# Linear attention of both streams in two PSUM banks of its own, stream 0's placed under the expert layers of stream 1

## The chip, the cores and the metric

The kernel runs on the 8 cores of one Trainium2 chip. Each core works on its own 2 of 16 sequences, and no core talks to another. The metric is the device time of the slowest core in microseconds. A core has TensorE (PE, matrix products into PSUM), VectorE (DVE), ScalarE (ACT), GpSimd (POOL, which here works on SBUF only) and SyncE (SP, which issues the transfers). Each engine runs one queue of instructions in the order in which they are written, and they meet through semaphores. PSUM has 8 banks of 128 x 512 float32.

## The reference

x is 16 x 256 x 128 in float32. Two transformer layers follow, each a mixer and an expert layer, each branch taken as `x = x + layernorm(branch(layernorm(x)))`.

- Layer 0: softmax attention with 16 heads of 64, then one shared expert and 8 experts of hidden size 256, of which a softmax router picks 2 per token.
- Layer 1: linear attention with 16 heads of 8, then a shared expert of size 128 and 16 experts of size 64, of which the router picks 2 per token inside the best 2 of 4 groups.

The linear attention is what the change moves:

```python
Q, K, V = ...                                   # x @ W.T, (B, L, 16, 8)
KV = einsum('blhd,blhe->blhde', K, V)
g = clip(sigmoid(x_heads @ gw.T), 1e-6, None)
log_c = clip(cumsum(log(g), axis=1), -30, 30)
Gc = exp(log_c) + 1e-6
R = silu(K @ sw.T)
S = cumsum(KV * R / Gc, axis=1) * Gc
out = einsum('blhd,blhde->blhe', Q, S) @ Wo.T
```

## The kernel before, in words

A core's two sequences are its two streams n = 0 and 1, with 256 tokens each in TT = 2 tiles t of 128. Everything stays in SBUF. Float32 products are made of three products of high and low parts (`product`, lines 115 to 119), so each activation that feeds one is split first: ScalarE writes the high part, VectorE or GpSimd subtracts it to get the low part.

Stages are numbered: (1, n) is the branch of the softmax attention of stream n, (2, n) of the layer 0 experts, (3, n) of the linear attention, (4, n) of the layer 1 experts. A stage ends with `branch_stats`, `add_branch`, `x_stats` and `make_y` on VectorE and `inverse_stds` on GpSimd (the power of -1/2), after which TensorE transposes y (`transpose_y`), ScalarE copies it (`yT_hi`) and VectorE makes the low part (`yT_lo`).

**Expert groups.** MOE lists 28 groups m. Groups 0 to 8 are layer 0 of stream 0, 9 to 17 layer 0 of stream 1, FIRST1 = 18 to 22 layer 1 of stream 0, SECOND1 = 23 to 27 layer 1 of stream 1. A group holds two experts of width 128 (the first of a layer 1 set only one). Its steps are `up(m)` on TensorE (12 products, two halves a and b), `silus(m)` on ScalarE from half a, `prod(m)` on VectorE from half b and the silu (for FIRST1 to SECOND1 + 2 ScalarE copies half b by `b_copy`, and GpSimd has `prod`), `gate_map(m)` on TensorE, which spreads the gates to the columns, `weigh(m)` on VectorE, `h_hi(m)` on ScalarE, `h_lo(m)` on GpSimd (in layer 1 behind its first two groups VectorE has half of it, `h_lo_half`), and `down(m)` on TensorE. `make_outT` on ScalarE reads the sum of the downs once a stage is through, and `transpose_back` turns it round.

**Linear attention.** `lin_project` (TensorE, 6 products) makes keys, queries, values and two gate rows of both tiles. `lin_exp`, `lin_log`, `lin_gate_exp` (ScalarE, for which another function table must be loaded than for silu) and `lin_gate_cost`, `lin_gate_open`, `lin_key_weights`, `lin_gate_sum`, `lin_weights` (VectorE) make the gates, the weighted keys kw and the queries qg, with `lin_cumulate` on TensorE between. `lin_outer` makes the products of keys and values, half the heads on VectorE and half on GpSimd; `lin_state` (TensorE, a product of 512 columns with a triangular matrix) makes the running sums; `lin_attend` (VectorE) multiplies them with the queries; `lin_sum` (TensorE, 8 products) sums over the key index; `lin_cross`, `lin_state0` and `lin_qT_copy` carry the state of the first tile to the second; `lin_oT_copy` and `lin_output` finish.

**Banks.** `misc` is half of bank 0 and is used by transposes, router and others one after another: `use_misc` makes each user wait for the last one's reader. Banks 1 to 3 are `ring3`, the ring of the up products. Banks 4 and 5 are `t_bank`, which hold attention transposes in layer 0. Bank 6 holds the down sums, bank 7 the gate maps. Stream 0's linear attention uses t_bank and stream 1's uses ring3, so `lin_project(1)` waits for the last product of layer 0 and `up(FIRST1)` waits for stream 1's last `lin_attend`.

**What sets the order.** Nothing plans it: the order of each engine is written out by hand as a list of calls (TensorE from line 653, ScalarE from 942, GpSimd from 1110, VectorE from 1509).

## Time and profile before

| | |
|---|---|
| time, median of 3 runs | 226.69 us (226.36 to 226.9) |
| time of the profiled execution | 226.65 us |
| its span, slowest core | 224.6 us |
| spans of the 8 cores | 221.8 to 224.6 us |
| busy in the span: TensorE, VectorE, ScalarE, GpSimd | 180.0, 154.0, 133.2, 112.2 us |
| experts of layer 0, stream 1: first up to last down | 123.0 to 154.8 us |
| linear attention: projection of stream 0 to output of stream 1 | 143.0 to 182.7 us |
| weight transfers | in the first 85 us or so (40 equal slices of the DMA row) |

Times in the text count from the start of the span. The 2.05 us between the span and the time lie outside what the profile shows.

### The profile page before, as it was taken

Reading aid. Unit: us, or ns where it says so; the run is one execution under the profiler, and the core shown is the slowest. Engines: PE = TensorE matmul, PEld = TensorE weight load, DVE = VectorE, ACT = ScalarE, POOL = GpSimd, SP = SyncE. Lnnn points to the kernel's source line nnn. Section 1 sums busy time; section 2 is a strip of 40 time slices with the busy share of each in tenths; the row PEclk is TensorE's granted clock in tenths of the full one; section 3 lists DMA queues with packets and bytes.
Section 4 is the critical chain, followed back from the end, with each engine's and each line's share of the span. In section 5 each row is a group of like instructions: output and inputs, shape, how many; then the busy total and the mean of one; then the engine's idle time right before and its main releaser. Section 6 shows DMA issues by size and latency. Waiting matters only on the chain. (4 is left out here: it accounts for less than half of the span.)

```text
span 224.6 us, 4054 instructions; the slowest of 8 cores (221.8 to 224.6 us)
## 1 busy us (share of the span) xinstructions
PE 180.0 (80%) x1318; PEld 148.7 (66%) x1318; DVE 154.0 (69%) x444; ACT 133.2 (59%) x339; POOL 112.2 (50%) x148
## 2 busy tenths in 40 slices
PE   0169689999999889889889798978697983597980
PEld 0068566777876657568879797965294673497870
DVE  1277456555465885695968858678839759898983
ACT  2247699989999996947334444571021066387640
POOL 1066334977879763521554566463305126056761
PEclk9999999999999999969999999997979999679998
DMA  5961800123330330000000000000000000000001
GB/s 83 234 243 57 261 3 0 12 96 107 98 105 12 108 105 0 3 0 1 1 3 0 3 0 0 3 1 0 0 3 0 0 0 0 3 3 0 0 3 47
DMA packets 3700, 8.97 MB, mean 40 GB/s; under 512 B 352, under 2 KB 1504, under 8 KB 3680
## 3 DMA queue, kind: packets, MB, share of 16 engines
q1 hardware_dynamic: 3392, 8.39, 12.5%
q10 hardware_dynamic: 288, 0.33, 0.8%
q8 instruction: 11, 0.18, 0.3%
q14 instruction: 9, 0.07, 0.1%
HBM read 8.45 MB, written 0.26 MB: 39 GB/s over the span
## 5 line engine op out<-in xcount | busy, mean ns | idle before, releaser
L1095 POOL TENSOR_TENSOR hw_lo<-h,hw_hi 128x512 fp32r<-128x512 f32 (+1 forms) x28 | 31.7, 1143 | 31.1 <-ACT hw_hi L896 30.9
L1068 POOL TENSOR_SCALAR probs<-probs,inv_sum 128x256 f32<-128x256 f32 x64 | 30.5, 489 | 22.2 <-DVE inv_sum L1312 21.6
L833 ACT ACTIVATE probs<-bank,neg_max 128x256 f32<-128x256 f32 x64 | 31.1, 517 | 2.7 <-DVE neg_max L1307 2.6
L117 PE MATMUL bank<-yT_hi,up_hi 128*128 128x256 f32 x108 | 31.8, 294 | 0.0
L118 PE MATMUL bank<-yT_lo,up_hi 128*128 128x256 f32 x108 | 30.8, 286 | 0.0
L119 PE MATMUL bank<-yT_hi,up_lo 128*128 128x256 f32 x108 | 30.8, 285 | 0.0
L896 ACT ACTIVATE hw_hi<-h 128x512 fp32r<-128x512 f32 (+1 forms) x28 | 17.0, 620 | 15.1 <-DVE h L1457 15.1
L449 PE MATMUL bank<-const,probs 128*128 128x128 f32 x128 | 17.9, 276 | 4.5 <-POOL probs L1068 3.6
L117 PEld LDWEIGHTS bank<-yT_hi,up_hi 128*128 128x128 f32 x108 | 21.3, 197 | 0.0
L118 PEld LDWEIGHTS bank<-yT_lo,up_hi 128*128 128x128 f32 x108 | 21.2, 196 | 0.0
L119 PEld LDWEIGHTS bank<-yT_hi,up_lo 128*128 128x128 f32 x108 | 21.2, 196 | 0.0
L847 ACT ACTIVATE pT<-bank 128x512 f32<-128x512 f32 x32 | 20.7, 649 | 0.3 <-PE bank L449 0.3
L1307 DVE TENSOR_REDUCE neg_max<-bank 128x2 f32<-128x512 f32 x32 | 20.5, 682 | 0.5 <-PE bank L424 0.4
L1432 DVE TENSOR_TENSOR h<-bank,silu 128x512 f32<-128x512 f32 x18 | 12.4, 689 | 10.0 <-ACT silu L884 8.4
L449 PEld LDWEIGHTS bank<-const,probs 128*128 128x128 f32 x128 | 14.1, 140 | 6.8 <-POOL probs L1068 5.4
L1312 DVE RECIPROCAL inv_sum<-row_sum 128x2 f32<-128x2 f32 x32 | 5.1, 163 | 19.0 <-ACT probs L833 18.9
L463 PE MATMUL bank<-pT,values 128*64 128x256 f32 x128 | 18.0, 403 | 0.0
L117 PE MATMUL bank<-hw_hi,down_hi 128*128 128x256 f32 x54 | 16.2, 301 | 2.1 <-POOL hw_lo L1095 1.7
L1457 DVE TENSOR_TENSOR h<-bank,h 128x512 f32<-128x512 f32 x24 | 16.4, 681 | 0.4 <-PE bank L561 0.3
L833 ACT ACTIVATION_READ_ACCUMULATOR probs<-bank,neg_max 128x1 f32 x64 | 16.0, 250 | 0.0
L119 PE MATMUL bank<-hw_hi,down_lo 128*128 128x256 f32 x54 | 15.6, 289 | 0.0
L118 PE MATMUL bank<-hw_lo,down_hi 128*128 128x256 f32 x54 | 15.6, 289 | 0.0
(209 smaller groups left out, 510.3 us busy)
## 6 DMA issues: line engine op xcount, KB each, us to landing
raw<-in_w SPq DMA_DIRECT2D x9, 576.0 KB, 4.0
raw<-in_w_qkv SPq DMA_DIRECT2D x3, 256.0 KB, 8.4
raw<-in_w_qkv SPq DMA_DIRECT2D x1, 512.0 KB, 9.5
raw<-in_w_out SPq DMA_DIRECT2D x1, 512.0 KB, 8.7
small<-in_small SPq DMA_DIRECT2D x1, 431.0 KB, 9.3
const<-in_const SPq DMA_DIRECT2D x1, 269.0 KB, 9.1
x<-in_x SPq DMA_DIRECT2D x2, 128.0 KB, 6.5
raw<-in_w_qkv ACTq DMA_DIRECT2D x1, 256.0 KB, 6.5
```

Of the source, the lines that this page charges most:

```text
L117: pe.matmul(out, wh, xh, start=start, stop=False)
L118: pe.matmul(out, wh, xl, start=False, stop=False)
L119: return pe.matmul(out, wl, xh, start=False, stop=stop)
L449: ins = pe.transpose(t_bank[k % 2][:, j * N + q * P:j * N + (q + 1) * P], probs[:, u % 4, q * N + j * P:q * N + (j + 1) * P], ident)
L463: ins = pe.matmul(o_bank[DH * head:DH * head + DH, 0:N], v, pT[:, (2 * g + head) % 4, j * N:(j + 1) * N], start=(j == 0), stop=(j == 1))
L833: ins = act.activation(probs[:, u % 4, q * N:(q + 1) * N], ring3[u % 3][:, q * N:(q + 1) * N], ACT.Exp, bias=neg_max[:, u % 4, q:q + 1], a ...
L847: act.activation(dst, t_bank[k % 2][:, :], ACT.Copy).then_inc(t_read, 1)
L896: act.activation(h_w[m % W_RING][0][:, 0:w], h[m % H_RING][:, 0:w], ACT.Copy).then_inc(h_hi_done, 1)
L1068: ins = pool.tensor_scalar(v, v, inv_sum[:, u % 4, q:q + 1], 1.0, ALU.mult, ALU.mult)
L1095: pool.tensor_tensor(h_w[m % W_RING][1][:, cols], h[m % H_RING][:, cols], as32(h_w[m % W_RING][0][:, cols]), ALU.subtract)\
L1307: dve.tensor_reduce(neg_max[:, u % 4, :], ring3[u % 3][:, :].rearrange("p (q k) -> p q k", q=2), AX, ALU.max, negate=True).then_inc(max_do ...
L1457: dve.tensor_tensor(v, g, v, ALU.mult).then_inc(h_done, 1)
```

## The change

Both streams' linear attention now uses t_bank (banks 4 and 5) for projection, states and sums, and misc for the cumulated gates and for the state that crosses from the first tile to the second. `lin_project(1)` waits for `lin_oT_ready` of stream 0 instead of the last product, `up(FIRST1)` no longer waits for the last attend, and the output of stage (3, 0) goes to the map bank and that of (3, 1) to t_bank[1]. `lin_outer` is divided by tiles: VectorE makes both halves of tile 0, GpSimd both of tile 1. `lin_qT_copy` is a VectorE copy inside `lin_state0`, and the queries are a call of their own. The routers of layer 1, the gate transposes and the transposed y of stage 3 use misc for both streams.

The four written orders are new from about group 8 on. Stream 0's linear attention stands between the groups 11 to 17 of stream 1; stream 1's stands beside the first layer 1 groups of stream 0. ScalarE has three `preload_act_table_set` of the logarithm table where it had two. The core of the diff (changes of bank names alone are left out):

```diff
-def proj_bank(n, t):
-    return ring3[t] if n else t_bank[t]
+def proj_bank(t):
+    return t_bank[t]
 def map_at(m):
     return t_bank[0] if MOE[m][0] and MAP_NO[m] % 2 else map_bank
-def cum_bank(n):
...
-    return {(3, 1): map_bank, (4, 0): t_bank[1]}.get((stage, n), misc)
-def yT_bank(stage, n):
-    return map_bank[:, 0:N] if (stage, n) == (3, 1) else misc
+    return {(3, 0): map_bank, (3, 1): t_bank[1], (4, 0): t_bank[1]}.get((stage, n), misc)
...
             if MAP_NO[m] <= MAP_NO[FIRST1 + 1] + 1:
                 pe.wait_ge(lin_oT_ready, STREAMS)
-                pe.wait_ge(yT_lo_ready, Y_NO[3, 1] + 1)
+                pe.wait_ge(branch_taken, TAKE_NO[3, 0] + 1)
...
-            pe.wait_ge(*prod_made(FIRST1 - 1))
+            pe.wait_ge(lin_oT_ready, n)
...
     def lin_cumulate(n):
         pe.wait_ge(ln_done, n + 1)
-        if n == 0:
-            pe.wait_ge(lin_proj_read, TT)
+        use_misc(lc_ready, n + 1)
         v = lg[n][:, :, :].rearrange("p t h -> p (t h)")
-        pe.matmul(cum_bank(n)[:, 0:TT * LH], c("tri"), v, start=True, stop=False)
-        pe.matmul(cum_bank(n)[:, LH:TT * LH], c("ones"), lg[n][:, 0, :], start=False, stop=True).then_inc(cum_done, 1)
+        pe.matmul(misc[:, 0:TT * LH], c("tri"), v, start=True, stop=False)
+        pe.matmul(misc[:, LH:TT * LH], c("ones"), lg[n][:, 0, :], start=False, stop=True).then_inc(cum_done, 1)
     def lin_cross(n):
         pe.wait_ge(kw_ready, n + 1)
-        pe.wait_ge(lc_ready, n + 1)
-        pe.matmul(proj_bank(n, 0)[:, 0:P], kw[n][:, 0, :], qkvr[n][:, 0, 2 * P:QKV], start=True, stop=True)\
-            .then_inc(cross_done, 1)
         pe.wait_ge(qg_ready, n + 1)
-        pe.transpose(proj_bank(n, 1)[:, 0:P], qg[n][:, 1, :], ident).then_inc(cross_done, 1)
+        use_misc(state0_ready, n + 1)
+        pe.matmul(tile(misc, 0), kw[n][:, 0, :], qkvr[n][:, 0, 2 * P:QKV], start=True, stop=True)
+        pe.transpose(tile(misc, 1), qg[n][:, 1, :], ident).then_inc(cross_done, 1)
     def lin_state(n, t, i):
-        k = n * TT + t
-        pe.wait_ge(kv2_ready if i else kv_ready, k + 1)
+        pe.wait_ge(kv2_ready if t else kv_ready, 2 * n + i + 1)
         if t == 0:
-            pe.wait_ge(qgT_ready if i else state0_ready, n + 1)
+            pe.wait_ge(lin_proj_read, TT * n + i + 1)
         else:
-            pe.wait_ge(qs_done, 2 * k - 1 + i)
-        pe.matmul(proj_bank(n, i)[:, :], c("tri"), kv[n][:, t, i * 2 * N:(i + 1) * 2 * N], start=True, stop=True)\
+            pe.wait_ge(qs_done, 4 * n + i + 1)
+        pe.matmul(proj_bank(i)[:, :], c("tri"), kv[n][:, t, i * 2 * N:(i + 1) * 2 * N], start=True, stop=True)\
             .then_inc(state_done, 1)
...
-        pe.wait_ge(qs_done, 2 * TT if n == 0 else 2 * (STATE_NO[n, t] + 1))
-        if n and t == 0:
-            pe.wait_ge(lin_oT_ready, n)
+        pe.wait_ge(qs_done, 4 * n + 3 + t)
...
-    for m in range(2, 12):
+    for m in range(2, 11):
         up(m)
         gate_map(m - 1)
         if m >= 3:
...
             route(0, 1)
         if m == 9:
             gates_across(0, 1)
+    down(8)
+    up(11)
+    transpose_back(2, 0)
+    gate_map(10)
     up(12)
-    transpose_back(2, 0)
     gate_map(11)
     down(9)
     up(13)
     gate_map(12)
     down(10)
+    transpose_y(2, 0)
     up(14)
+    lin_project(0)
     gate_map(13)
+    down(11)
+    lin_cumulate(0)
     up(15)
     gate_map(14)
-    down(11)
-    transpose_y(2, 0)
+    down(12)
     up(16)
+    lin_state(0, 0, 0)
     gate_map(15)
-    lin_project(0)
+    down(13)
+    lin_state(0, 0, 1)
+    lin_cross(0)
     up(17)
     gate_map(16)
-    down(12)
-    down(13)
+    down(14)
+    lin_state(0, 1, 0)
     gate_map(17)
-    down(14)
     down(15)
-    lin_cumulate(0)
+    lin_state(0, 1, 1)
     down(16)
-    lin_cross(0)
     down(17)
     transpose_back(2, 1)
-    for i in range(2):
-        lin_state(0, 0, i)
-    lin_state(0, 1, 0)
+    lin_sum(0, 0)
+    lin_sum(0, 1)
+    lin_output(0)
     transpose_y(2, 1)
-    lin_state(0, 1, 1)
     lin_project(1)
-    lin_sum(0, 0)
     lin_cumulate(1)
-    lin_sum(0, 1)
+    transpose_y(3, 0)
+    lin_state(1, 0, 0)
+    lin_state(1, 0, 1)
+    route(1, 0)
     lin_cross(1)
-    lin_output(0)
-    for t in range(TT):
-        for i in range(2):
-            lin_state(1, t, i)
+    up(FIRST1)
+    lin_state(1, 1, 0)
+    lin_state(1, 1, 1)
+    up(FIRST1 + 1)
     lin_sum(1, 0)
-    transpose_y(3, 0)
     lin_sum(1, 1)
-    route(1, 0)
+    up(FIRST1 + 2)
     lin_output(1)
-    for m in range(FIRST1, FIRST1 + 4):
-        up(m)
-    transpose_y(3, 1)
-    route(1, 1)
+    up(FIRST1 + 3)
     gates_across(1, 0)
     up(FIRST1 + 4)
     gate_map(FIRST1 + 1)
     gate_map(FIRST1 + 2)
     down(FIRST1)
+    transpose_y(3, 1)
+    gate_map(FIRST1 + 3)
+    down(FIRST1 + 1)
+    route(1, 1)
     up(SECOND1)
-    gate_map(FIRST1 + 3)
+    gate_map(FIRST1 + 4)
+    down(FIRST1 + 2)
     up(SECOND1 + 1)
+    down(FIRST1 + 3)
+    up(SECOND1 + 2)
+    down(FIRST1 + 4)
+    up(SECOND1 + 3)
     gates_across(1, 1)
-    up(SECOND1 + 2)
-    down(FIRST1 + 1)
-    gate_map(FIRST1 + 4)
-    up(SECOND1 + 3)
     gate_map(SECOND1 + 1)
     gate_map(SECOND1 + 2)
-    down(FIRST1 + 2)
     up(SECOND1 + 4)
-    down(FIRST1 + 3)
     gate_map(SECOND1 + 3)
-    down(FIRST1 + 4)
-    gate_map(SECOND1 + 4)
     down(SECOND1)
     transpose_back(4, 0)
+    gate_map(SECOND1 + 4)
     for m in range(SECOND1 + 1, len(MOE)):
         down(m)
     transpose_back(4, 1)
...
-    for m in range(2, 15):
+    for m in range(2, 14):
         h_hi(m - 2)
+        if m == 11:
+            make_outT(2, 0)
         silus(m)
         if m == 6:
             yT_hi(1, 1)
         if m == 9:
             gT_hi(0, 1)
-        if m == 11:
-            make_outT(2, 0)
-    silus(15)
     yT_hi(2, 0)
-    silus(16)
-    h_hi(13)
-    h_hi(14)
-    silus(17)
-    h_hi(15)
+    h_hi(12)
+    silus(14)
     act.preload_act_table_set("natural_log_exp_and_others")
     lin_exp(0)
+    lin_read(0, 0)
     lin_log(0)
-    lin_read(0)
+    lin_read(0, 1)
+    h_hi(13)
+    lin_gate_exp(0)
+    silus(15)
+    h_hi(14)
+    silus(16)
+    h_hi(15)
+    silus(17)
     h_hi(16)
     h_hi(17)
-    lin_gate_exp(0)
-    lin_qT_copy(0)
+    act.preload_act_table_set("natural_log_exp_and_others")
     make_outT(2, 1)
+    lin_oT_copy(0)
     yT_hi(2, 1)
     lin_exp(1)
+    lin_read(1, 0)
     lin_log(1)
-    lin_read(1)
+    lin_read(1, 1)
     lin_gate_exp(1)
-    lin_oT_copy(0)
-    lin_qT_copy(1)
     yT_hi(3, 0)
     route_exp(0)
-    lin_oT_copy(1)
-    for m in range(FIRST1, FIRST1 + 4):
+    for m in range(FIRST1, FIRST1 + 3):
         silus(m)
         b_copy(m)
-    yT_hi(3, 1)
-    act.preload_act_table_set("natural_log_exp_and_others")
-    route_exp(1)
+    lin_oT_copy(1)
+    silus(FIRST1 + 3)
+    b_copy(FIRST1 + 3)
     gT_hi(1, 0)
-    h_hi(FIRST1)
     silus(FIRST1 + 4)
     b_copy(FIRST1 + 4)
+    h_hi(FIRST1)
     h_hi(FIRST1 + 1)
+    act.preload_act_table_set("natural_log_exp_and_others")
+    yT_hi(3, 1)
+    route_exp(1)
+    h_hi(FIRST1 + 2)
     silus(SECOND1)
     b_copy(SECOND1)
+    h_hi(FIRST1 + 3)
     silus(SECOND1 + 1)
-    gT_hi(1, 1)
-    h_hi(FIRST1 + 2)
     b_copy(SECOND1 + 1)
     silus(SECOND1 + 2)
     b_copy(SECOND1 + 2)
-    h_hi(FIRST1 + 3)
+    h_hi(FIRST1 + 4)
+    gT_hi(1, 1)
+    h_hi(SECOND1)
     silus(SECOND1 + 3)
-    h_hi(FIRST1 + 4)
-    h_hi(SECOND1)
+    make_outT(4, 0)
     silus(SECOND1 + 4)
-    h_hi(SECOND1 + 1)
-    make_outT(4, 0)
-    for m in range(SECOND1 + 2, len(MOE)):
+    for m in range(SECOND1 + 1, len(MOE)):
         h_hi(m)
     make_outT(4, 1)
...
-    def lin_outer(n, t):
+    def lin_outer(n, t, i):
         pool.wait_ge(kw_ready, n + 1)
-        pool.tensor_tensor(*outer(n, t, 1), ALU.mult).then_inc(kv2_ready, 1)
+        pool.tensor_tensor(*outer(n, t, i), ALU.mult).then_inc(kv2_ready, 1)
...
-    for m in range(2, FIRST1):
+    for m in range(2, 16):
         h_lo(m - 2)
         if m == 3:
             inverse_stds(1, 1, "branch")
...
             route_exp(1)
         if m == 10:
             pool.memset(gate_b[:, :, :], 0.0).then_inc(gate_b_zeroed, 1)
+        if m == 11:
+            inverse_stds(2, 0, "branch")
         if m == 12:
-            inverse_stds(2, 0, "branch")
-        if m == 13:
             inverse_stds(2, 0, "y")
-    h_lo(FIRST1 - 2)
-    h_lo(FIRST1 - 1)
-    lin_outer(0, 0)
+    h_lo(14)
+    lin_outer(0, 1, 0)
+    h_lo(15)
+    lin_outer(0, 1, 1)
+    h_lo(16)
+    h_lo(17)
     inverse_stds(2, 1, "branch")
-    lin_outer(0, 1)
     inverse_stds(2, 1, "y")
-    lin_outer(1, 0)
-    lin_outer(1, 1)
-    inverse_stds(3, 0, "branch", "y")
+    inverse_stds(3, 0, "branch")
+    inverse_stds(3, 0, "y")
+    lin_outer(1, 1, 0)
+    lin_outer(1, 1, 1)
+    for m in range(FIRST1, FIRST1 + 4):
+        prod(m)
     inverse_stds(3, 1, "branch")
-    prod(FIRST1)
+    prod(FIRST1 + 4)
     inverse_stds(3, 1, "y")
-    for m in range(FIRST1 + 1, FIRST1 + 4):
-        prod(m)
     h_lo(FIRST1)
-    prod(FIRST1 + 4)
     h_lo(FIRST1 + 1)
+    h_lo(FIRST1 + 2)
     prod(SECOND1)
-    h_lo(FIRST1 + 2)
+    h_lo(FIRST1 + 3)
     prod(SECOND1 + 1)
+    h_lo(FIRST1 + 4)
     prod(SECOND1 + 2)
-    h_lo(FIRST1 + 3)
-    h_lo(FIRST1 + 4)
     h_lo(SECOND1)
...
+    def lin_queries(n):
         dve.tensor_tensor(lheads(qg[n][:, :, :]), lheads(qkvr[n][:, :, 0:P]), over(gc[n]), ALU.mult).then_inc(qg_ready, 1)
     def lin_state0(n):
-        dve.wait_ge(cross_done, 2 * n + 1)
-        dve.tensor_tensor(state0[n][:, :], proj_bank(n, 0)[:, 0:P], c("blocks"), ALU.mult).then_inc(state0_ready, 1)
-    def lin_outer(n, t):
+        dve.wait_ge(cross_done, n + 1)
+        own.done(dve.tensor_tensor(state0[n][:, :], tile(misc, 0), c("blocks"), ALU.mult))
+        dve.tensor_copy(qgT[n][:, :], tile(misc, 1)).then_inc(state0_ready, 1)
+    def lin_outer(n, t, i):
         dve.wait_ge(kw_ready, n + 1)
-        dve.tensor_tensor(*outer(n, t, 0), ALU.mult).then_inc(kv_ready, 1)
+        dve.tensor_tensor(*outer(n, t, i), ALU.mult).then_inc(kv_ready, 1)
...
-    for m in range(2, FIRST1):
+    for m in range(2, 11):
         prod(m)
         if m - 1 in MAP_NO:
             weigh(m - 1)
-        if m == 15:
-            yT_lo(2, 0)
         if m == 2:
             branch_stats(1, 1)
         if m == 3:
...
             route0_gates(1)
         if m == 9:
             gT_lo(0, 1)
-        if m == 12:
-            branch_stats(2, 0)
-        if m == 13:
-            add_branch(2, 0)
-            x_stats(2, 0)
-            add_shift(2, 0)
-        if m == 14:
-            make_y(2, 0)
+    branch_stats(2, 0)
+    prod(11)
+    weigh(10)
+    add_branch(2, 0)
+    x_stats(2, 0)
+    weigh(11)
+    prod(12)
+    make_y(2, 0)
+    prod(13)
+    yT_lo(2, 0)
+    weigh(12)
+    add_shift(2, 0)
+    prod(14)
     lin_gate_cost(0)
-    weigh(FIRST1 - 1)
     lin_gate_open(0)
+    weigh(13)
+    lin_gate_sum(0)
     lin_key_weights(0)
-    lin_gate_sum(0)
     lin_weights(0)
-    lin_outer(0, 0)
+    weigh(14)
+    lin_outer(0, 0, 0)
+    prod(15)
+    lin_outer(0, 0, 1)
+    lin_queries(0)
+    weigh(15)
+    prod(16)
+    lin_attend(0, 0, 0)
+    prod(17)
+    weigh(16)
+    lin_attend(0, 0, 1)
+    weigh(17)
     lin_state0(0)
-    lin_outer(0, 1)
+    lin_attend(0, 1, 0)
+    lin_attend(0, 1, 1)
     branch_stats(2, 1)
-    lin_attend(0, 0, 0)
     add_branch(2, 1)
     x_stats(2, 1)
     add_shift(2, 1)
-    lin_attend(0, 0, 1)
     make_y(2, 1)
-    lin_attend(0, 1, 0)
+    branch_stats(3, 0)
     yT_lo(2, 1)
-    lin_attend(0, 1, 1)
+    add_branch(3, 0)
+    x_stats(3, 0)
     lin_gate_cost(1)
     lin_gate_open(1)
     lin_gate_sum(1)
+    make_y(3, 0)
     lin_key_weights(1)
     lin_weights(1)
-    lin_outer(1, 0)
+    lin_outer(1, 0, 0)
+    lin_outer(1, 0, 1)
+    yT_lo(3, 0)
+    lin_queries(1)
+    lin_attend(1, 0, 0)
+    lin_attend(1, 0, 1)
+    route1_scores(0)
     lin_state0(1)
-    lin_outer(1, 1)
-    branch_stats(3, 0)
-    lin_attend(1, 0, 0)
-    add_branch(3, 0)
-    lin_attend(1, 0, 1)
-    x_stats(3, 0)
     lin_attend(1, 1, 0)
-    make_y(3, 0)
     lin_attend(1, 1, 1)
-    yT_lo(3, 0)
+    route1_probs(0)
+    route1_groups()
+    branch_stats(3, 1)
+    route1_end(0)
+    add_branch(3, 1)
+    x_stats(3, 1)
+    gT_lo(1, 0)
+    make_y(3, 1)
+    weigh(FIRST1 + 1)
+    weigh(FIRST1 + 2)
+    yT_lo(3, 1)
+    weigh(FIRST1 + 3)
+    route1_scores(1)
+    weigh(FIRST1 + 4)
+    route1_probs(1)
+    route1_groups()
+    route1_end(1)
     add_shift(3, 0)
     take_shift(0)
-    route1_scores(0)
-    branch_stats(3, 1)
-    route1_probs(0)
-    add_branch(3, 1)
-    x_stats(3, 1)
-    route1_groups()
-    make_y(3, 1)
     add_shift(3, 1)
     take_shift(1)
-    yT_lo(3, 1)
-    route1_end(0)
-    route1_scores(1)
-    route1_probs(1)
-    gT_lo(1, 0)
-    route1_groups()
-    weigh(FIRST1 + 1)
-    route1_end(1)
-    weigh(FIRST1 + 2)
+    h_lo_half(FIRST1 + 2)
+    h_lo_half(FIRST1 + 3)
+    h_lo_half(FIRST1 + 4)
     gT_lo(1, 1)
-    h_lo_half(FIRST1 + 2)
-    weigh(FIRST1 + 3)
-    weigh(FIRST1 + 4)
-    h_lo_half(FIRST1 + 3)
     weigh(SECOND1 + 1)
```

## Rows read from the trace of the kernel before

**Rows 1.** Windows: busy us of each engine, granted TensorE clock, DMA share, GB/s.

```profile
core 5: us, PE busy (x) PEld busy (x) DVE busy (x) ACT busy (x) POOL busy (x), PEclk, DMA share, GB/s
...
130.00:150.00 20.00, 18.55 (x150) 17.93 (x148) 14.51 (x38) 11.63 (x23) 10.91 (x12) 1.00 0.00 1
...
155.00:182.00 27.00, 21.47 (x114) 15.38 (x114) 18.50 (x60) 3.82 (x14) 6.44 (x7) 0.94 0.00 1
160.00:165.00 5.00, 4.29 (x14) 3.31 (x15) 2.56 (x8) 0.78 (x4) 0.00 (x0) 0.68 0.01 3
...
190.00:195.00 5.00, 1.73 (x8) 1.40 (x8) 4.41 (x20) 1.67 (x2) 1.26 (x1) 0.75 0.02 3
195.00:200.00 5.00, 4.80 (x26) 4.70 (x26) 4.16 (x24) 3.77 (x8) 0.84 (x2) 0.57 0.01 3
200.00:205.00 5.00, 3.53 (x28) 3.17 (x28) 4.48 (x15) 2.76 (x7) 3.16 (x3) 1.00 0.00 0
```

**Rows 2.** Chain that ended last: start us, us, engine, tile, line.

```profile
174.44 0.70 DVE qs L1507
...
176.37 1.78 PE bank L639 x16
...
182.74 0.51 DVE stats L1185 x2
...
193.30 0.42 DVE yT_lo L1206
...
203.67 0.19 DVE gate_b L1358
...
221.86 0.43 DVE x L1266
```

**Rows 3.** Timeline of TensorE: start us, us, line, operation, out<-in, count.

```profile
133.93 0.29 PE L117 MATMUL bank<-yT_hi,up_hi 128*128 128x256 f32 x1
...
135.31 0.28 PE L558 MATMUL bank<-gT,pick 128*128 128x256 f32 x1
...
143.02 0.35 PE L117 MATMUL bank<-proj_hi,yT_hi 128*128 128x416 f32 x1
...
144.16 0.28 PE L117 MATMUL bank<-yT_hi,up_hi 128*128 128x256 f32 x1
...
173.67 1.10 PE L626 MATMUL bank<-kv,const 128*128 128x512 f32 x2 [0.80 <-DVE qs L1507]
...
195.80 0.56 PE L117 MATMUL bank<-yT_hi,up_hi 128*128 128x256 f32 x1
...
198.50 1.00 PE L561 MATMUL bank<-gT,pick 128*128 128x256 f32 x4
```

**Rows 4.** Timeline of VectorE.

```profile
139.53 0.68 DVE L1457 TENSOR_TENSOR h<-bank,h 128x512 f32<-128x512 f32 x1
...
152.72 1.55 DVE L1497 TENSOR_TENSOR kv<-kw,qkvr 128x512 f32<-128x512 f32 x1
...
154.39 0.68 DVE L1497 TENSOR_TENSOR kv<-kw,qkvr 128x512 f32<-128x512 f32 x1
...
192.54 0.48 DVE L1253 TENSOR_SCALAR x<-x,shift 128x128 f32<-128x128 f32 x2
...
197.34 0.37 DVE L1390 TENSOR_TENSOR eight<-logit 128x16 f32<-128x16 f32 x1
...
201.36 1.94 DVE L1334 TENSOR_TENSOR hit<-const,top_place 128x32 f32<-128x32 f32 x2
```

**Rows 5.** Timeline of ScalarE.

```profile
146.19 1.28 ACT L1007 ACT_TABLE_LOAD   x1
...
184.12 0.84 ACT L887 ACTIVATE silu<-bank,small 128x256 f32<-128x256 f32 x2
```

**Rows 6.** Timeline of GpSimd.

```profile
128.76 1.30 POOL L1095 TENSOR_TENSOR hw_lo<-h,hw_hi 128x512 fp32r<-128x512 f32 x1 [2.48 <-ACT hw_hi L896]
...
152.54 1.18 POOL L1108 TENSOR_TENSOR kv<-kw,qkvr 128x512 f32<-128x512 f32 x1 [0.36 <-DVE kw L1486]
...
190.09 1.26 POOL L1102 TENSOR_TENSOR h<-b_part,silu 128x512 f32<-128x512 f32 x1 [0.58 <-ACT b_part L910]
```

63 lines of the change are left out of this document (25 added, 38 removed).

## The prediction, made before the result was known

> **What bounds the kernel now.** I read the windows first: per stretch, how busy each engine is and which clock TensorE gets. No engine is full behind 150 us: in 155 to 182 VectorE works 18.5 of 27 us and ScalarE 3.8, in 190 to 195 TensorE works 1.73 of 5 [rows 1]. So the second half is bound by order and waits, not by one engine's sum. Then the chain of waits [rows 2]: its last third belongs to one stream. It runs through stream 1's last attend (174.44), column sums on TensorE (176.37), the statistics of its output (182.74), transposed y (193.30), gates (203.67, written by 203.9) and the last add (221.86 plus 0.43, so 222.3). Stream 1 is the late one, and the new time is made of the delay of each of these milestones. Then the timelines, for prices [rows 3 to 6].
>
> Names: F is FIRST1 (18), S is SECOND1 (23); groups 0 to 17 are layer 0, 9 to 17 stream 1's. I walk the new orders by hand with the durations of the old profile: an instruction starts when its engine is free and its waits are met. It stands on the profiled execution (span 224.6, time 226.65; the median of the runs is 226.69), and a shift of the end in the span is taken as a shift of the time.
>
> **Prices.** TensorE: an up of 12 products 1.38 (133.93 to 135.31), so a down of six 0.72; the projection 1.14 (143.02 to 144.16); a state 1.10; a column sum 1.8 [rows 2]; an up at the low clock 2.70 (195.80 to 198.50) [rows 3]. VectorE: a weigh or prod 0.68 (0.60 to the next start), an outer product alone 0.68, the group choice of the second router 2.5 (from 197.34 to the weigh at 199.84), two take_shifts 0.48 [rows 4]; its end 1.75 and the statistics with variance 1.0 are the sums of their small pieces. ScalarE: a table load 1.28, silu 0.84 for two halves, 0.75 to the next start, b_copy the same [rows 5]; h_hi 0.63. GpSimd: h_lo 1.30, prod 1.26 [rows 6], rstd 0.69.
>
> **Step 1, stream 0's attention put between stream 1's experts (129 to 160).** VectorE gets key weights, weights, queries, its outer products and four attends there, some 7.0 us of work. The cover is its idle time among the experts, 5.5 of 20 us in 130 to 150 [rows 1], so it does not all fit; and each piece waits for another engine. down(8) now stands ahead of up(11) and waits for h_lo(8), which ends at 130.06 [rows 6]; TensorE stands from 129.26 to 130.1, up(11) starts at 130.8 where it started at 129.26. For that make_outT(2,0) comes at 131.0 instead of 131.7, yT_lo(2,0) at 139.9 instead of 142.6, the projection ends at 141.5. ScalarE loads its table until 142.9 and lin_log ends at 143.7: TensorE's queue stands at lin_cumulate(0) from 142.2 to 143.8, up(15) behind it. kw is ready at 147.45. silus(15) needs the silu table again: two more loads than before in all, 2.56 us, this one on the path of up(16). lin_state(0,0,0) runs 148.7 to 149.8, the second half 150.8 to 151.9; lin_cross(0) waits for the queries (152.35), and up(17) behind it ends at 154.6 instead of 145.5. Then prod(17) 155.4, weigh(16) 156.0, weigh(17) 157.5, h_hi(17) 158.2, GpSimd's h_lo(17) 159.5, down(17) 160.4. Before it ended at 154.8. **Shift +5.6.** Attention 0 itself finishes at 159.3, 3.5 earlier.
>
> Of the 5.6, 3.1 is GpSimd in VectorE's way. The outer product at 152.72 took 1.55, while GpSimd's own ran from 152.54 for 1.18; alone, at 154.39, it took 0.68. A weigh, which has one operand in PSUM, is 0.68 beside anything [rows 4, 6]. I charge 1.1 (gc behind h_lo(13)), 0.85 (outer behind h_lo(14)) and 1.15 (queries behind GpSimd's outer product). Bounds: 0 if none meets, 5 if the key weights and kw are met too; I take three meetings, the number the old attention of stream 0 had.
> The Trainium skill (SBUF — State Buffer, section Who interferes with whom) says that VectorE with two SBUF inputs and GpSimd reading SBUF exclude each other for a whole instruction, and the first to start wins; that speaks against putting this attention beside the h_lo stream. By that rule the step is +5.6, with free ports it would be +2.5; the trace agrees with the rule (1.55 against 0.68).
>
> **Step 2, stream 1 through its states.** outT 160.8, transpose, statistics, y(2,1) at 166.2, 5 us after the transpose as before. TensorE meanwhile does both sums and the output of stream 0 (161.1 to 166.4), hidden but for 0.2. VectorE takes the branch statistics of (3,0) ahead of yT_lo(2,1), which ends at 167.8. Projection until 169.1, 1.2 cheaper than the old one, which had the low clock (0.68 in 160 to 165 [rows 1]). kw 173.4. The outer products, two on each engine, meet again, 1.56 and 1.35 as before, and end at 176.4. States, route(1,0), lin_cross(1) behind the scores, up(F), last state 182.35, last attend 183.05 against 177.93. **Shift +5.1**, a change of -0.5.
>
> **Step 3, sums and output of stream 1.** TensorE puts up(F+1) (1.4) ahead of the sums, 183.75 to 187.7, and up(F+2) behind them. ScalarE's lin_oT_copy(1) now stands behind silus(F+2) and b_copy(F+2), which want up(F+2): 188.6 plus twice 0.75 is 190.05, copy 190.45, output 191.25 against 182.70. **Shift +8.5**, a change of +3.4: 1.4 for the up, 2.0 for ScalarE's order. The wait for ring3's banks that goes lets up(F) start early, but those ups now lie on the late stream's path.
>
> **Step 4, to the transposed y and the gates.** GpSimd's rstd_branch(3,1) stands behind prod(F+3), which wants up(F+3), silu and b_copy: 195.6 instead of 193.0; VectorE uses the wait for route1_end(0), 192.3 to 194.0. Variance of y 197.35; rstd_y is behind prod(F+4): 198.7, y 199.4. ScalarE loads a table (to 202.0) ahead of yT_hi(3,1); yT_lo(3,1) 202.8 against 193.7, +9.1. Scores 204.2; TensorE first does up(S), so weigh(F+4) ends at 205.9, then probabilities, groups with 0.8 of interference, end: gates of stream 1 at 211.5 against 203.9. **Shift +7.6**, a change of -0.9: the old stretch had interference too (a pair of hits took 1.94 at 201.36 [rows 4]).
>
> **Step 5, behind the gates.** The dearest. TensorE's order is down(F+2), up(S+1), down(F+3), up(S+2), down(F+4), up(S+3), and only then gates_across(1,1). down(F+2) needs h_lo_half(F+2), which VectorE does behind route1_end(1), both add_shifts and both pairs of take_shifts: 1.7 and 0.43, so 213.65. TensorE has nothing from 205.3 to there, 8.3 us, with three ups queued behind. Then 0.72, 1.38, 0.72, 1.38 make 217.85. h_hi(F+4) stands on ScalarE behind silus(S+2) and b_copy(S+2), done 219.4; GpSimd's h_lo(F+4) 220.1; VectorE's gT_lo(1,1) is queued behind its own half of it. down(F+4) with its bias 221.1, up(S+3) 222.5, gates_across 222.9, gT_lo 223.7, map 224.1. Then VectorE's weighs, two prods, half splits until weigh(S+4) at 229.3, statistics, last half split 231.05; down(S+4) 232.3, transpose 233.3, variance 234.3, rstd 235.05, last add 236.4. From gates to end 24.9 us against 222.3 - 203.9 = 18.4: **+6.5**.
>
> **Clock.** The granted clock was 0.75 and 0.57 of full in 190 to 200, after TensorE had worked only 1.73 of 5 us [rows 1], and an up at that level took 2.70, not 1.38 [rows 3]. Behind an 8 us pause up(S+1) meets the low level in part or whole: 0 to 1.3, I take 0.7.
>
> **Sum.** 5.6 - 0.5 + 3.4 - 0.9 + 6.5 + 0.7 = 14.8; 226.65 + 14.8 = 241.5 us, 6.5% slower. Its own range: down by 3.1 (no interference), 0.7 (clock) and 2 (waits of step 4 overlapping better) to 235.7; up by 1.9 interference, 0.6 clock and 2 in the route to 246.
>
> **Rivals.**
> A. *The front is absorbed, only the tail is longer.* If GpSimd and VectorE never meet (-3.1) and VectorE finds cover for another 2.5 us, down(17) stays at 154.8; 14.8 - 5.6 = 9.2, less 2 to 3 that a less crowded VectorE gains in steps 2 to 4: 233. For it: VectorE idles 5.5 of 20 us in 130 to 150 [rows 1]. Against: every added operation first waits for one on another engine. 0.17.
> B. *The low clock holds behind the pause.* Behind 213.6 TensorE has four ups and five downs, 5.5 and 4.0 us; at the low level they cost nearly double, some 6 us of it on the path: 248. Against: after 195 to 200 at 0.57 the old trace was back at 1.00 in 200 to 205 [rows 1]. 0.12.
> C. *Faster: the overlap pays.* Attention 0 costs nothing among the experts, and stream 1's attention from 155 on has VectorE to itself, with the experts of F under it. The tail's 6.5 us come back in any case, so the gates must come before 197.4. VectorE waited 8.5 us in 155 to 182 [rows 1]; all of it saved gives 226.65 - 8.5 + 6.5 = 224.7. It decides at down(17) by 155 and the gates by 197. Against: steps 3 and 4 are waits written into the orders. 0.07.
> D. *The parts cancel*, within 0.2% (about the least that a measurement of this kernel tells from no change, 0.45 us): 0.02.
> Forecast 0.62.
>
> **How the numbers follow.** Likeliest 241.5. Faster by over 0.2%: 0.07; within: 0.02; slower: 0.91. The range takes in A's middle and B's: 232 to 248; outside are C, D and the far parts of A and B, about 0.2.
>
> **What would show it.** Step 1: down(17) ending near 160, TensorE waiting at lin_cumulate(0) and lin_cross(0), outer products of VectorE over 1 us. Step 3: lin_oT_copy(1) directly behind b_copy(F+2). Step 4: rstd_branch(3,1) directly behind a prod. Step 5: TensorE idle some 8 us ahead of down(F+2), released by VectorE's h_lo_half; gates_across(1,1) some 10 us after the gates are written. The prediction falls if down(17) stays at 155, or if the pause ahead of down(F+2) is under 4 us.

## The result, and the profile after

The change made the kernel slower: 250.53 us (median of 10 runs, from 250.12) against 226.57 for the kernel before, a ratio of 1.107, 95% interval 1.104 to 1.110. The forecast was 241.5, range 232 to 248. The direction was right, and so were most of the waits that were named; the size was not. (Each run's ratio leaves out executions in which the cores of one die had a lower clock and a longer time than the others; of these ten those of 258.53 and 259.37 us are left out.)

The profiled execution took 249.69 us, its slowest core 0 spans 247.5; the median of the eight spans is 246.4, where it was 223.3, so +23.1. The mean granted clock was 0.917 to 0.931, where it was 0.928 to 0.973. All rows of after in this section are of core 0. The last number but two of a window is the granted clock; 1.00 is TensorE's upper level of 2.4 GHz and 0.50 the lower of 1.2 GHz. Windows, in the columns of [rows 1]:

```profile
core 0: us, PE busy (x) PEld busy (x) DVE busy (x) ACT busy (x) POOL busy (x), PEclk, DMA share, GB/s
130.00:150.00 20.00, 16.66 (x119) 15.88 (x118) 15.14 (x38) 10.83 (x21) 8.00 (x8) 0.91 0.00 1
155.00:182.00 27.00, 20.29 (x101) 14.71 (x100) 18.11 (x58) 8.16 (x17) 9.53 (x10) 0.82 0.00 1
...
175.00:180.00 5.00, 4.40 (x14) 2.90 (x12) 3.21 (x7) 0.82 (x2) 1.17 (x1) 0.50 0.00 0
180.00:185.00 5.00, 5.00 (x24) 3.73 (x23) 2.25 (x7) 2.09 (x5) 0.72 (x1) 0.74 0.00 0
...
195.00:200.00 5.00, 3.75 (x18) 3.63 (x18) 3.13 (x10) 1.68 (x5) 1.75 (x2) 0.66 0.00 0
...
205.00:210.00 5.00, 3.77 (x18) 3.71 (x18) 1.40 (x4) 2.02 (x4) 1.18 (x1) 0.50 0.00 0
210.00:215.00 5.00, 0.93 (x5) 0.64 (x3) 3.65 (x15) 2.90 (x5) 2.13 (x3) 0.50 0.01 2
215.00:220.00 5.00, 0.35 (x2) 0.38 (x3) 4.39 (x26) 0.00 (x0) 0.00 (x0) 0.50 0.00 0
220.00:225.00 5.00, 5.00 (x31) 5.00 (x30) 0.00 (x0) 1.68 (x4) 0.24 (x1) 0.65 0.00 0
```

Two things are to be seen. In 155 to 182 VectorE is no busier than before (18.1 of 27 us against 18.5). And the low level of the clock, 0.50, fills four of these windows of 5 us and part of three more. From 210 to 220 TensorE works 1.28 of 10 us.

In the windows that the forecast read, those of core 5, the lowest was 0.57 [rows 1]. The other cores of the same old trace show more of the low level: five of them had 0.50 in 190 to 195, and cores 0 and 1 had 0.81 in 200 to 205 and in 205 to 210, where core 5 had 1.00. From the gates to the last add these two took 19.6 us and the other six 18.4 to 18.5. Core 0 of before:

```profile
200.00:205.00 5.00, 4.11 (x31) 3.89 (x30) 4.05 (x9) 3.51 (x10) 3.06 (x4) 0.81 0.00 0
```

The chain that ended last (start us, us, engine, tile, line):

```profile
173.82 3.78 PE bank L602 x4
...
185.19 3.57 PE bank L610 x32
...
192.44 0.51 DVE stats L1163 x2
...
194.80 1.41 DVE gate L1336 x2
...
201.74 0.69 POOL rstd_y L1038
```

It runs through the same stages of stream 1 as before [rows 2]. GpSimd's rstd_y is a new link. The gate write of stream 0 was in the old chain too, but short:

```profile
195.10 0.29 DVE gate L1358 x2
```

TensorE's timeline, where the old one had the projection, the states and the ups of [rows 3]:

```profile
167.72 0.43 PE L117 MATMUL bank<-proj_hi,yT_hi 128*128 128x416 f32 x1 [1.02 <-ACT yT_hi L773]
...
206.32 0.55 PE L117 MATMUL bank<-hw_hi,down_hi 128*128 128x256 f32 x1 [1.23 <-POOL hw_lo L1071]
...
219.65 0.55 PE L117 MATMUL bank<-hw_hi,down_hi 128*128 128x256 f32 x1 [8.72 <-DVE hw_lo L1423]
...
221.06 0.41 PE L117 MATMUL bank<-yT_hi,up_hi 128*128 128x256 f32 x1
...
224.30 0.28 PE L117 MATMUL bank<-yT_hi,up_hi 128*128 128x256 f32 x1
```

VectorE, to be read against [rows 4]:

```profile
145.88 1.24 DVE L1462 TENSOR_SCALAR gc<-gexp 128x32 f32<-128x32 f32 x1
...
149.81 1.46 DVE L1479 TENSOR_TENSOR kv<-kw,qkvr 128x512 f32<-128x512 f32 x1
151.19 1.29 DVE L1468 TENSOR_TENSOR qg<-qkvr,gc 128x256 f32<-128x256 f32 x1
...
217.31 0.29 DVE L1336 TENSOR_TENSOR gate_b<-hit,probs_e 128x32 f32<-128x32 f32 x2
```

GpSimd and ScalarE, against [rows 5, 6]:

```profile
145.81 1.28 POOL L1071 TENSOR_TENSOR hw_lo<-h,hw_hi 128x512 fp32r<-128x512 f32 x1 [2.69 <-ACT hw_hi L875]
149.44 1.28 POOL L1071 TENSOR_TENSOR hw_lo<-h,hw_hi 128x512 fp32r<-128x512 f32 x1 [2.36 <-ACT hw_hi L875]
150.68 1.52 POOL L1084 TENSOR_TENSOR kv<-kw,qkvr 128x512 f32<-128x512 f32 x1
...
194.79 1.26 POOL L1078 TENSOR_TENSOR h<-b_part,silu 128x512 f32<-128x512 f32 x1 [2.08 <-ACT b_part L887]
196.01 0.74 POOL L1038 TENSOR_TENSOR rstd_branch<-var_eps,const 128x2 f32<-128x2 f32 x1
...
200.52 1.26 POOL L1078 TENSOR_TENSOR h<-b_part,silu 128x512 f32<-128x512 f32 x1 [3.77 <-ACT b_part L887]
201.74 0.69 POOL L1038 TENSOR_TENSOR rstd_y<-var_eps,const 128x2 f32<-128x2 f32 x1
```

```profile
190.45 0.84 ACT L887 ACTIVATE b_part<-bank,small 128x256 f32<-128x256 f32 x2
191.16 0.40 ACT L913 ACTIVATE lin_oT<-bank 128x256 f32<-128x256 f32 x1
```

The milestones (us, end of each) beside the forecast's:

| | before | forecast | after, core 0 | after, core 4 |
|---|---|---|---|---|
| down(17) | 154.8 | 160.4 | 160.4 | |
| last attend, stream 1 | 177.9 | 183.05 | 184.6 | 181.8 |
| its output done | 182.7 | 191.25 | 192.4 | 189.8 |
| yT_lo(3,1) | 193.7 | 202.8 | 207.0 | 204.3 |
| gates of stream 1 | 203.9 | 211.5 | 217.6 | 214.9 |
| last add | 222.3 | 236.4 + 0.7 | 245.2 | 242.5 |

### The profile page after: what moved, and what is told of

Read it like the earlier page. It is cut to its first block, busy times and chain, and to the rows that moved or that the text cites. A ratio compares the mean times of both kernels' runs of the same rounds, so it can differ in the third digit from the quotient of the medians.

```text
span 247.5 us, 4057 instructions; the slowest of 8 cores (244.8 to 247.5 us)
## 1 busy us (share of the span) xinstructions
PE 186.7 (75%) x1318; PEld 153.5 (62%) x1318; DVE 153.7 (62%) x446; ACT 136.2 (55%) x339; POOL 112.7 (46%) x148
## 4 chain that ended last, share of the span: by engine, by line
PE 36%; DVE 18%; issue 16%; ACT 13%; POOL 12%; DMA 3%; POOLq 0%; SPq 0%; DVEq 0%; ACTq 0%
POOL hw_lo L1071 7%; PE bank L117 7%; PE bank L119 5%; PE bank L118 5%; ACT probs L812 5%; PE bank L437 4%; PE bank L412 4%; DMA raw<-in_w_qkv 3%; PE bank L610 3%; PE bank L451 3%; PE bank L602 2%; ACT pT L826 2%; DVE h L1435 2%; DVE stats L1163 2%; POOL probs L1044 2%
## 5 line engine op out<-in xcount | busy, mean ns | idle before, releaser
L117 PE MATMUL bank<-yT_hi,up_hi 128*128 128x256 f32 x108 | 34.1, 315 | 0.4 <-ACT silu L863 0.4
L118 PE MATMUL bank<-yT_lo,up_hi 128*128 128x256 f32 x108 | 32.3, 299 | 0.0
L119 PE MATMUL bank<-yT_hi,up_lo 128*128 128x256 f32 x108 | 32.2, 298 | 0.0
L117 PE MATMUL bank<-hw_hi,down_hi 128*128 128x256 f32 x54 | 17.2, 319 | 16.1 <-DVE hw_lo L1423 9.4
L1078 POOL TENSOR_TENSOR h<-b_part,silu 128x512 f32<-128x512 f32 (+1 forms) x8 | 9.1, 1134 | 31.4 <-ACT b_part L887 31.4
L117 PEld LDWEIGHTS bank<-yT_hi,up_hi 128*128 128x128 f32 x108 | 22.5, 208 | 0.9 <-ACT silu L863 0.6
L117 PEld LDWEIGHTS bank<-hw_hi,down_hi 128*128 128x128 f32 x54 | 11.1, 205 | 19.1 <-issue 15.0
L118 PEld LDWEIGHTS bank<-yT_lo,up_hi 128*128 128x128 f32 x108 | 22.6, 209 | 0.2 <-issue 0.2
L119 PEld LDWEIGHTS bank<-yT_hi,up_lo 128*128 128x128 f32 x108 | 22.6, 209 | 0.0
L866 ACT ACTIVATE silu<-bank,small 128x256 f32<-128x256 f32 x18 | 7.6, 471 | 19.6 <-PE bank L119 19.6
L437 PEld LDWEIGHTS bank<-const,probs 128*128 128x128 f32 x128 | 14.1, 140 | 6.8 <-POOL probs L1044 5.4
L1290 DVE RECIPROCAL inv_sum<-row_sum 128x2 f32<-128x2 f32 x32 | 5.1, 163 | 19.0 <-ACT probs L812 18.9
```

The source lines that it names most:

```text
L117: pe.matmul(out, wh, xh, start=start, stop=False)
L118: pe.matmul(out, wh, xl, start=False, stop=False)
L119: return pe.matmul(out, wl, xh, start=False, stop=stop)
L437: ins = pe.transpose(t_bank[k % 2][:, j * N + q * P:j * N + (q + 1) * P], probs[:, u % 4, q * N + j * P:q * N + (j + 1) * P], ident)
```

## The experiments

There were twelve runs, each beside the kernel before on the same chip. A ratio is to the kernel before; the changed kernel's is 1.107. Chips differ a little, so what a run wins is the difference of the ratios times 226.4 us, unless the text says otherwise. F is FIRST1, S is SECOND1.

**tail_half: the half splits ahead of the route.** VectorE's order:

```diff
     route1_scores(1)
+    h_lo_half(FIRST1 + 2)
     weigh(FIRST1 + 4)
+    h_lo_half(FIRST1 + 3)
...
     route1_end(1)
+    h_lo_half(FIRST1 + 4)
...
-    h_lo_half(FIRST1 + 2)
-    h_lo_half(FIRST1 + 3)
-    h_lo_half(FIRST1 + 4)
```

> The changed kernel with one edit of VectorE's order: h_lo_half(FIRST1+2) stands behind route1_scores(1), h_lo_half(FIRST1+3) behind weigh(FIRST1+4), h_lo_half(FIRST1+4) behind route1_end(1), instead of all three behind both take_shifts. Theory (waits written into the order): TensorE's pause ahead of down(FIRST1+2), 8.7 us before, shrinks to under 1.5; the down and the two ups behind it run under the router's arithmetic, gates_across(1,1) comes some 9 us earlier, so 250.5 less 8 to 10 is about 241.5. Rival (the path is VectorE's routing and GpSimd's splits, TensorE's pause is slack): under 2 us gained, 248.5 or more.

Measured 247.11 us, ratio 1.093 (1.090 to 1.096): 3.2 won, not 9, and more than the rival's 2; neither number came out. TensorE's and VectorE's timelines of this kernel, its slowest core 5:

```profile
212.81 0.55 PE L117 MATMUL bank<-hw_hi,down_hi 128*128 128x256 f32 x1 [0.47 <-POOL hw_lo L1071]
...
222.99 0.55 PE L561 MATMUL bank<-gT,be2w_hi 128*128 128x256 f32 x1 [4.65 <-DVE hw_lo L1423]
```

```profile
211.70 0.43 DVE L1423 TENSOR_TENSOR hw_lo<-h,hw_hi 128x256 fp32r<-128x256 f32 x1 [0.81 <-ACT hw_hi L875]
...
214.37 0.60 DVE L1423 TENSOR_TENSOR hw_lo<-h,hw_hi 128x256 fp32r<-128x256 f32 x1 [1.23 <-ACT hw_hi L875]
...
217.31 1.30 DVE L1383 TENSOR_TENSOR quad<-quad 128x32 f32<-128x32 f32 x1
...
220.65 1.31 DVE L1312 TENSOR_TENSOR hit<-const,top_place 128x32 f32<-128x32 f32 x2
```

The pause of 8.72 ahead of down(F+2) is gone (0.47), and from the gates to the end it takes 20.6 us instead of 27.6. But the gates come later: from yT_lo(3,1) it takes 14.1 us instead of 10.6, since VectorE now waits for ScalarE in the middle of the route (0.81 and 1.23) and, with TensorE going on, GpSimd's work falls beside the route's small pieces (1.30, 1.31). A new pause of 4.65 stands ahead of down(F+4). This core was also 1.6 us later than core 0 of after at its output already, ahead of anything that the edit touches. VectorE, which would end the pause, is also what the route needs, so moving the splits alone gives back at the gates about half of what it takes from the pause.

**fill: unread products in TensorE's pauses.** The result of these products is used by nothing; they only keep the engine working.

```diff
+    def fill(k, m):
+        if m > FIRST1:
+            pe.wait_ge(*b_read(m - 2))
+        for _ in range(k):
+            pe.matmul(ring3[2 * m % 3][:, 0:N], ...)
...
     gate_map(FIRST1 + 4)
+    fill(56, SECOND1 + 1)
     down(FIRST1 + 2)
...
```

> The changed kernel with products that nobody reads put on TensorE into its pauses behind the projection of stream 1 (28), ahead of lin_output(1) (8), gates_across(1,0) (14), down(FIRST1) (20), route(1,1) (8), down(FIRST1+2) (56) and down(FIRST1+4) (16); nothing else differs. Theory (low clock is the term the sum lacked): the granted clock goes to 0.9 or more in 170 to 230, states, ups and downs there take their short durations, and the end comes 4 to 6 us earlier, about 245.5. Rival (low clock stands in slack, the waits of the order are the cost): within 1.5 us of 250.5, or later if the added products themselves lie on the path.

Measured 245.5 us, ratio 1.087 (1.084 to 1.090): 4.5 won, inside the theory's 4 to 6. The products did not keep the clock everywhere. Windows of the slowest core, 3; the second holds the pause:

```profile
180.00:185.00 5.00, 5.00 (x22) 3.14 (x22) 2.41 (x10) 1.86 (x6) 0.72 (x1) 0.73 0.00 0
...
210.00:215.00 5.00, 3.69 (x31) 3.49 (x30) 4.52 (x27) 0.00 (x0) 0.98 (x2) 1.00 0.00 0
215.00:220.00 5.00, 4.47 (x26) 4.50 (x27) 0.72 (x3) 1.68 (x4) 0.33 (x1) 0.68 0.00 0
```

And of core 0, the only one whose clock was 1.00 in all windows from 165 to 230:

```profile
180.00:185.00 5.00, 5.00 (x35) 4.04 (x35) 3.56 (x14) 2.66 (x7) 1.46 (x2) 1.00 0.00 0
...
215.00:220.00 5.00, 5.00 (x45) 5.00 (x44) 0.00 (x0) 3.55 (x9) 1.30 (x1) 1.00 0.00 0
```

In the pause the clock is 1.00 where it was 0.50, but the 56 products are through some 2 us ahead of its end, and behind it the clock fell on seven of the eight cores. These two stretches are where core 3 is late: from the projection to the output it takes 23.8 us against core 0's 22.1, from the gates to the last add 27.4 against 25.9. Core 0's milestones are 182.6, 190.4, 203.7, 212.2 and 238.1, within 1.7 us of the forecast's at each one. From its projection to its last add it takes 69.8 us, where core 0 of after takes 77.5 and no core of after less than 75.5. So where the low clock is wholly gone some 6 to 8 us are gone with it, and the 4.5 is what the slowest core shows of this.

**ot_first: the output copy ahead of the silu.**

```diff
-    for m in range(FIRST1, FIRST1 + 3):
+    for m in range(FIRST1, FIRST1 + 2):
         silus(m)
         b_copy(m)
     lin_oT_copy(1)
+    silus(FIRST1 + 2)
+    b_copy(FIRST1 + 2)
```

> The changed kernel with lin_oT_copy(1) ahead of silus(FIRST1+2) on ScalarE instead of behind it and b_copy(FIRST1+2). Step 3 of the prediction: lin_output(1) comes 2.0 us earlier, measured gap in the trace between lin_sum's end and lin_output is 2.6. Theory: 1.5 to 2.0 of it reaches the end, 248.7. Rival (rstd_branch(3,1) behind prod(FIRST1+3) sets the next step and that is unmoved): the gain is lost by the add_branch, within 0.7 of 250.5.

Measured 251.8 us, ratio 1.113 (1.110 to 1.116): nothing won, and 1.4 us lost, so neither number came out. The rival had the gain lost by add_branch, and the trace speaks against that too: up to the gates the gain is there (core 7: output done 188.0, gates 212.9, against 189.8 and 214.9 on core 4 of after, the cores least delayed in each). But from the gates to the end it takes 30.1 us instead of 27.6. The clock is 0.50 from 195 to 220 on that core, where core 4 of after had 0.80 in 195 to 200 and 0.54 in 200 to 205, and it is 0.70 in 225 to 230, where core 4 of after was back at 1.00. The copy's wait is real, and 2 us, yet it bought no time here.

**rstd_first: each power of -1/2 one product earlier on GpSimd.**

```diff
-    for m in range(FIRST1, FIRST1 + 4):
+    for m in range(FIRST1, FIRST1 + 3):
         prod(m)
     inverse_stds(3, 1, "branch")
-    prod(FIRST1 + 4)
+    prod(FIRST1 + 3)
     inverse_stds(3, 1, "y")
+    prod(FIRST1 + 4)
```

> The changed kernel with inverse_stds(3,1) on GpSimd one product earlier each: the branch ahead of prod(FIRST1+3), y ahead of prod(FIRST1+4). Step 4 of the prediction: y(3,1), written at 203.5, is 3 us or more earlier; if that is the path, the end is 247.5. Rival: transpose_y(3,1) is queued behind down(FIRST1), which waits for the low part of FIRST1 at 203.1, so y early gains at most 0.5: 250.

Measured 249.53 us, ratio 1.106 (1.102 to 1.109), not told apart from after. y(3,1) comes at 196.7 on core 0 and the end at 239.7, against 200.8 and 242.5 on core 4 of after, so the rival's reason, at most 0.5 of it reaching the end, does not hold on this core. The slowest cores do not follow (spans 242.0 to 246.5): core 7 takes 29.4 us from the gates to the end, core 0 27.8, and core 7's clock fell a second time where core 0 had 1.00:

```profile
225.00:230.00 5.00, 3.92 (x22) 3.55 (x22) 0.38 (x1) 0.79 (x3) 1.42 (x3) 0.66 0.00 0
```

For the time the run is inconclusive, since the slowest core sets it.

**old_front: TensorE's, ScalarE's, GpSimd's and VectorE's orders up to stream 1's projection as before**, in the new banks. The end of TensorE's part:

```diff
...
     down(15)
-    lin_state(0, 1, 1)
+    lin_cumulate(0)
     down(16)
+    lin_cross(0)
     down(17)
     transpose_back(2, 1)
+    lin_state(0, 0, 0)
+    lin_state(0, 0, 1)
+    lin_state(0, 1, 0)
+    transpose_y(2, 1)
+    lin_state(0, 1, 1)
     lin_sum(0, 0)
     lin_sum(0, 1)
     lin_output(0)
-    transpose_y(2, 1)
     lin_project(1)
```

> The changed kernel with the front undone: all four engines do stream 0's linear attention behind the layer 0 experts of stream 1 in the order of the kernel before, still in t_bank and misc; from lin_project(1) on the order is the changed one. Theory of step 1 (the interleaving delays down(17) by 5.6 us and this is added to the end): down(17) is back at 154.8 and the end comes 4 to 6 us earlier, about 245.5. Rival (the shared banks hold stream 1 back in either order: lin_project(1) cannot start before stream 0's sums are copied out of t_bank): stream 0's last attend is back at 162.8, its sums and output end at 166 to 167, lin_project(1) starts within 1.5 us of the changed kernel's 167.7, and the end gains 0.5 to 1.5: 249.5.

Measured 251.57 us, ratio 1.109 (1.105 to 1.113): nothing won, the rival's answer. The layer 0 experts were back at 155 (155.1 on core 5, 153.1 to 156.0 on all), but the projection started at 167.74 on core 5, against 167.72 in after:

```profile
167.27 0.71 PE L623 MATMUL bank<-small,lin_oT 128*128 128x128 f32 x4 [0.47 <-ACT lin_oT L911]
167.74 0.43 PE L117 MATMUL bank<-proj_hi,yT_hi 128*128 128x416 f32 x1
```

In after ScalarE's yT_hi had released it; here stream 0's output copy does: with attention 0 late again, its sums and output hold the shared banks until then.

**before_wait: that condition**, put into the kernel before, whose banks stay. TensorE does stream 0's sums and output ahead of the projection, and ScalarE does lin_oT_copy(0) ahead of lin_exp(1); the other orders are those of before.

```diff
     def lin_project(n):
...
         pe.wait_ge(*prod_made(FIRST1 - 1))
+        pe.wait_ge(lin_oT_ready, n)
...
-    lin_project(1)
     lin_sum(0, 0)
-    lin_cumulate(1)
     lin_sum(0, 1)
-    lin_cross(1)
     lin_output(0)
+    lin_project(1)
+    lin_cumulate(1)
+    lin_cross(1)
```

> The kernel before with its banks and all its orders, but lin_project(1) waits for the copy of stream 0's output, with the sums and the output of stream 0 ahead of it on TensorE and lin_oT_copy(0) ahead of lin_exp(1) on ScalarE. This is the condition that the shared banks set, alone. Theory (the banks cost what their wait costs): stream 0's last attend ends at 162.8, both sums 3.7, copy and output 1.1, so the projection starts at 167.7 instead of 162.1, +5.6 us until the end of the kernel: 226.4 + 5.6 = 232.0, 231 to 233. Rival (the order, not the banks, made the loss of old_front and both_old; VectorE's work in the gap is only moved): under 229.

Measured 232.55 us, ratio 1.029 (1.026 to 1.032), so 6.5 us, inside the theory's 231 to 233. TensorE's timeline of core 5:

```profile
162.76 3.84 PE L640 MATMUL bank<-const,qs 128*128 128x128 f32 x32 [0.78 <-DVE qs L1508]
167.30 0.71 PE L651 MATMUL bank<-small,lin_oT 128*128 128x128 f32 x4 [0.47 <-ACT lin_oT L941]
167.77 0.43 PE L117 MATMUL bank<-proj_hi,yT_hi 128*128 128x416 f32 x1
```

Attend, sums, copy, output, projection: one chain, where the projection stood at 162.1 before. So the wait that the shared banks set, with the two changes of order that go with it, costs 6.5 us. Part of it may be clock: the granted mean is 0.934 to 0.953 here and 0.928 to 0.973 in the kernel before.

**old_tail_only: the orders behind gates_across(1,0) as before on all four engines** (part of TensorE's shown).

```diff
     gates_across(1, 0)
     up(FIRST1 + 4)
+    transpose_y(3, 1)
     gate_map(FIRST1 + 1)
     gate_map(FIRST1 + 2)
+    route(1, 1)
     down(FIRST1)
-    transpose_y(3, 1)
+    up(SECOND1)
     gate_map(FIRST1 + 3)
-    down(FIRST1 + 1)
-    route(1, 1)
-    up(SECOND1)
...
+    up(SECOND1 + 1)
+    gates_across(1, 1)
```

> The changed kernel with the order from gates_across(1,0) on as in the kernel before, on all four engines: gates_across(1,1) behind up(SECOND1+1), the downs of FIRST1+2 to +4 behind it, h_lo_half behind gT_lo(1,1), the take_shifts in the wait for lin_output(1), transpose_y(3,1) and route(1,1) ahead of down(FIRST1). Theory (steps 4 and 5): from the gates of stream 1 to the last add it takes 18 to 19 us instead of 27.6, and the gates are 2 to 3 us earlier, so the end is 10 to 12 us earlier: 239.5. Rival (the moved halves of the split and the ups only change places, as behind h_lo_half's move alone, which gave 3.4 of the expected 9): 5 us or less, 245.5 or more.

Measured 238.73 us, ratio 1.054 (1.051 to 1.057): 12.0 us, half of the loss, as expected. From gates to end 19.7 us on core 1, against 27.6.

**both_old: old_front, the old tail, ot_first and rstd_first together.**

> Both of the above, and lin_oT_copy(1) ahead of silus(FIRST1+2) and inverse_stds(3,1) one product earlier: what is left of the change is the banks, TensorE's order from lin_project(1) to up(FIRST1+3) and the division of the outer products. If the parts add: about 250.5 - 1 - 11 - 2 = 236.5. If the front's 5.6 us returns once the tail is short: 232 or less. If the stretch from lin_project(1) to lin_output(1) is the rest of the loss, it takes about 24 us here against 20.6 in the kernel before.

Measured 235.62 us, ratio 1.039 (1.036 to 1.043), near the 236.5 of parts that add; the front's 5.6 us did not return. The projection starts at 168.03 here too (core 5). From there to stream 1's output it takes 23.0 us on this core, where the kernel before takes 20.6 and before_wait 19.0 on theirs: the new order between the two costs time of its own. From the output to the gates it takes 18.9 us, where the other two take 21.1 and 21.3.

**both_old_fill is the kernel of both_old once more**, without any of the products that its expectation describes. So the expectation was not tested by this run:

> To be run as both_old with unread products ahead of each pause of TensorE from 148 on (18 in all ahead of down(16) and lin_cross(0), 36 between lin_project(1) and lin_state(1,0,0), 24 ahead of gates_across(1,0), 6 ahead of transpose_y(3,1), 18 ahead of gates_across(1,1)). Theory: of the 9.2 us left in both_old, 5.6 are the banks and the rest is the low clock in 155 to 160, 175 to 180 and 200 to 205: 235.6 less 3 = 232.6, within 1. Rival (the rest is order, waits that stay): 234.8 or more.

Measured 234.56 us, ratio 1.040 (1.038 to 1.042). As a second run of both_old it agrees with the first in the ratio.

**both_old_prod: both_old with unread products**, the kernel that was meant.

> The kernel that the run both_old_fill was meant to be: that run was given the file of both_old without a change by a mix-up, so its expectation was not tested, and it stands as a second run of both_old (234.56 us, ratio 1.04; the first was 235.62, 1.0394). This one is both_old with 18 unread products ahead of down(16) and lin_cross(0), 36 between lin_project(1) and lin_state(1,0,0), 24 ahead of gates_across(1,0), 6 ahead of transpose_y(3,1), 18 ahead of gates_across(1,1). Theory: of the 8 to 9 us left in both_old, 5.6 to 6.7 are the banks (before_wait measured 232.55) and most of the rest is the low clock that the traces of both_old show in 150 to 160, 175 to 180 and 200 to 205: about 232.3, within 1, with a mean clock above 0.96. Rival (the rest is waits written into the order): 234.3 or more although the clock rises.

Measured 232.89 us, ratio 1.032 (1.028 to 1.035), as the theory had it: 1.8 us less than both_old. The mean clock is 0.958 to 0.980, where it was 0.917 to 0.938. One window of core 5, first of both_old, then of this kernel, which still falls to 0.66 in the next one:

```profile
175.00:180.00 5.00, 4.18 (x8) 2.07 (x8) 4.47 (x7) 0.00 (x0) 3.05 (x2) 0.50 0.00 0
```

```profile
175.00:180.00 5.00, 3.03 (x12) 1.67 (x13) 4.50 (x8) 0.31 (x2) 2.65 (x2) 1.00 0.00 0
```

With the old orders and most of the clock kept, the new banks leave the kernel 3.2% slower. That lies beside before_wait's 2.9%, but before_wait has no products, and the kernel before gains 0.6% from such products itself (before_fill2, below). Like against like, both_old_prod to before_fill2, it is 3.8%, or 8.6 us: some 2 us more than the banks' wait as before_wait has it. Which order costs them was not tested; the stretch from the projection to the output (22.4 us on core 0 here, with the clock at 1.00 throughout, against 19.2 on core 0 of before_fill2) is the candidate.

**before_fill: the kernel before with unread products**, 16 ahead of transpose_y(2,1), 38 and 6 around transpose_y(3,1), 9 ahead of gates_across(1,1).

> The kernel before with products that nobody reads in three of TensorE's pauses: 16 ahead of transpose_y(2,1), 38 ahead of transpose_y(3,1) and 6 behind it, 9 ahead of gates_across(1,1). Theory (TensorE's low clock lies on the path of the late stream): lin_project(1) takes 1.3 us instead of 2.4, the sums behind it 1.8 instead of 2.4, the routing of stream 1 0.8 instead of 1.4, and the end comes 1.5 to 2.5 us earlier, about 224. Rival (the path runs through VectorE there, or the added products stand in the way): within 0.5 us of 226, or slower.

Measured 225.78 us (12 runs), ratio 0.9973 (0.9958 to 0.9988): faster by 0.27%. The time is the rival's, though a small gain is told apart from none. The clock still fell in 150 to 155 on seven of the eight cores (0.50 to 0.77).

**before_fill2: also 9 ahead of down(16) and 7 ahead of lin_output(1).**

> before_fill with 9 more unread products ahead of down(16), in the wait for GpSimd's h_lo(16), where the clock fell to 0.50 to 0.74 in 150 to 155 on four cores read, and 7 ahead of lin_output(1). Theory: the states of 154 to 157 run at 0.55 us a product instead of up to 1.1 on all cores, and the late cores come 0.5 to 1 earlier: 225.3. Rival (stream 1 waits there for VectorE and not for the states, or the new products delay down(16)): 225.8 or more, as before_fill.

Measured 224.15 us, ratio 0.994 (0.991 to 0.996), 0.6% faster than before and the fastest of the kernels here. The gain over before_fill is 0.8 us, as the theory had it (0.5 to 1). Core 5 of the kernel before had 0.68 in 160 to 165 [rows 1], and this in 150 to 155:

```profile
150.00:155.00 5.00, 3.54 (x15) 2.98 (x15) 4.64 (x8) 0.73 (x4) 3.36 (x3) 0.66 0.01 2
```

Core 5 of before_fill2:

```profile
150.00:155.00 5.00, 3.99 (x16) 2.32 (x17) 4.72 (x13) 0.66 (x2) 2.31 (x4) 1.00 0.00 0
...
160.00:165.00 5.00, 5.00 (x45) 4.99 (x43) 2.74 (x11) 1.78 (x7) 0.45 (x1) 1.00 0.01 3
```

## Why the prediction was wrong, step by step

**The sum by the runs.** In ratios, times 226.4 us: after is +24.2. Old tail orders take 12.0 of it (1.107 to 1.054). Old front, copy and powers earlier take 3.2 together (to 1.040, the mean of the two runs of both_old). From there to before_wait (1.029) it is 2.5, of which 1.8 is clock by both_old_prod; before_wait has lost clock too, so like against like some 2 us of order are left there (see both_old_prod). The last 6.5 is the banks' wait. The low clock is no fifth part beside these; it lies within them, 4.5 by fill's ratio, and 6 to 8 by its core 0. The differences carry an error of about 1 us each.

**Step 1 (+5.6 at down(17)): right, but there was a second bound just as late.** down(17) ended at 160.4 as worked out, and the three meetings were where they were put: gc 1.24, outer product 1.46, queries 1.29, where the old trace has 0.17, 0.68 and 0.42 for them alone, so 2.7 for 3.1 charged. The Trainium skill (SBUF — State Buffer, section Who interferes with whom) has the first to start keep the shared ports for its whole instruction, and the trace agrees for a piece of 32 columns also: gc, begun behind the h_lo at 145.81, ends at 147.12, where the h_lo ends at 147.09. In the medians of the eight cores the shift is +6.6 (153.8 to 160.4), since core 5, the forecast's, was the latest of the old ones. What the forecast lacked is the other side. In the diff it is one line, `pe.wait_ge(lin_oT_ready, n)`; I took stream 0's sums and output as work that TensorE does meanwhile, and did not price their chain as a bound. With attention 0 early the experts are late and the projection starts at 167.72; with it late, as before, the banks hold the projection until 167.74. old_front won nothing for that reason, and my theory for it was wrong. Rival A's condition did not come about, since down(17) did not stay at 154.8; what it would have given is not shown, because old_front frees the experts only by making attention 0 late.

**Steps 2 and 3 (+5.1, +8.5): right in what they name, short by the clock.** On core 0 +6.7 and +9.7. The first two states of stream 1 took 3.78 (173.82, four products) beside a clock of 0.50, where the forecast's price is 2.2; on core 0 of fill the last attend ended at 182.6, below the forecast's 183.05. lin_oT_copy(1) stands directly behind b_copy(F+2), 191.16 behind 190.45, TensorE waiting 1.25 for it.

**Step 4 (-0.9): measured +4.0.** The order is as foretold, rstd_branch(3,1) directly behind a prod (196.01 behind 194.79), rstd_y behind the next (201.74 behind 200.52). The miss is in their times. The gate write met GpSimd's product (1.41 instead of 0.29), and up(F+4) ran from 196.6 to 199.5, 2.9 us instead of 1.4, so that rstd_y ended at 202.4 instead of 198.7. Then down(F+1) and the route ran at 0.50 as well. With the products in (fill), core 0 takes 21.8 from output to gates, where the forecast had 20.3 and core 0 of after 25.2.

**Step 5 (+6.5): measured +9.2 with the clock.** The pause was 8.72 us for 8.3, its releaser was h_lo_half, and gates_across(1,1) began 13.4 us after the gates on core 4 (228.3), for 11 in the forecast. In fill the stretch took 25.9 on core 0, with the clock at 1.00, for 24.9 in the forecast, and 27.4 on the other seven, where the clock fell behind the pause. tail_half shows what moving the splits alone gives (3.2), old_tail_only what the whole old order gives (12.0).

**The clock (+0.7, bound 1.3): measured 4.5 on the slowest core, 6 to 8 where it is wholly gone. This is the term that failed the sum.** I priced one up behind the one long pause, and took the quick return to 1.00 on core 5 of the old trace [rows 1] for its behaviour everywhere, though cores 0 and 1 of that trace had 0.81 there and took 1.1 us longer behind the gates. The new order has TensorE in short pieces with waits between them from 170 on, and the low level held through stretches that look busy: 4.40 of 5 us in 175 to 180 at 0.50, since at that level the same products fill nearly twice the time (products of 256 columns follow each other by 0.21 us in the up at 221.06 and by 0.12 in the one at 224.30). Rival B had the right mechanism, 248 us, but for a stretch behind 213.6 alone; 0.12 was too little for it. On core 0 the stretch from the projection to the last add took 77.5 us in after and 69.8 in fill, so 7.7 for the clock; with that the sum is 14.8 - 0.7 + 7.7 = 21.8, or 248.5, and 1.2 is left to the 249.7 of the profiled execution.

**Right:** slower, given 0.91; the stages of the chain; both waits of order in steps 3 and 4; the place and length of the pause.

## What to carry to other kernels

When two users of a buffer are to share it, find the last reader of the first and the first writer of the second, and price that chain as a bound of its own, before asking what the engines do meanwhile. When an order is rewritten so that TensorE works in short pieces, price each stretch at both clock levels, not only the one behind the longest pause, and read the clock of every core and not of one. And before a wait enters a sum as a gain, look for another that ends beside it: old_front took over 5 us away at one place and won nothing.

## What the runs showed of the hardware

Unread products in TensorE's pauses keep more of the clock, and in a kernel bound by waits they pay: 4.5 us in after, 1.8 in both_old, 0.6% in the kernel before. They do not keep all of it: in fill the 56 products stopped some 2 us ahead of the pause's end, and seven of eight cores fell behind it (0.68 in 215 to 220 on core 3) where core 0 stayed at 1.00. The clock falls in different places on different cores of one run, though all do the same work: in 180 to 185 it was 0.74 on core 0 of after and 1.00 on core 4, in 200 to 205 0.80 and 0.54. The spans of after were 244.8 to 247.5, those of ot_first 245.3 to 251.0. With before_fill2 they were 220.1 to 221.7, where the kernel before had 221.8 to 224.6. The slowest core is the time, so a gain on most cores need not show in it: rstd_first had cores at 242.0 and one at 246.5.
